# Own-row products of a maximum layer made ahead of time, stored in DRAM and added by an identity product

**Trace summary.** How to read it: one execution, slowest core, us unless ns; L and a number is a source line. 1 busy time by engine, 2 the same in 40 slices (tenths; PEclk the granted TensorE clock), 3 DMA queues, 4 the chain that set the end, 5 groups by cost and what they waited for, 6 DMA issues and landing times.

```text
span 2768.8 us, 32361 instructions
## 1 busy us (share of the span) xinstructions
PE 2002.0 (72%) x10926; PEld 1293.8 (47%) x10926; DVE 1615.6 (58%) x2953; ACT 537.4 (19%) x1100; POOL 1525.2 (55%) x1487
## 2 busy tenths in 40 slices
PE   4999355556725998934999999988999315645465
PEld 3555244444314876512444444435888204534354
DVE  8794666653356776045777777755022555665654
ACT  1344133321124433301101111111012010010100
POOL 0145777777774332257777777700012777777763
PEclk9999555558967999967999999999999557767787
DMA  4335666664437986357777777723333334444452
GB/s 133 121 141 178 175 170 165 169 168 148 142 105 236 333 286 219 129 153 213 227 230 223 224 219 225 223 67 128 99 102 103 97 105 149 124 150 136 141 129 87
DMA packets 245588, 454.98 MB, mean 164 GB/s; under 512 B 118029, under 2 KB 148245, under 8 KB 238642
## 3 DMA queue, kind: packets, MB, share of 16 engines
q0 software_dynamic: 88016, 283.11, 34.7%
q1 hardware_dynamic: 63646, 111.60, 12.0%
q10 hardware_dynamic: 93764, 58.28, 7.0%
HBM read 358.46 MB, written 94.48 MB: 164 GB/s over the span
## 4 chain that ended last, share of the span: by engine, by line
PE 31%; POOL 9%; DVE 6%; DMA 5%; issue 5%; DVEq 1%; ACT 0%; SPq 0%; ACTq 0%
PE ps_o L1387 15%; POOL G L795 9%; PE ps_o L1435 5%; DMA G<-table,idx 4%; PE ps_T L1367 3%; PE ps_T L1370 3%; PE ps_T L1435 2%; DVE acc L1769 2%; DVE H L2191 1%; DMA G<-table_hp,idx 1%; PE ps_o L1512 1%; DVE acc L1775 1%; PE ps_T L1512 1%; DVE acc L1810 1%; PE ps_m L1471 1%
## 5 line engine op out<-in xcount | busy, mean ns | idle before, releaser
L795 POOL DMA_INDIRECT G<-table,idx x832 | 848.2, 1019 | 259.9 <-issue 215.2
L1775 DVE TENSOR_TENSOR acc<-acc,G 128x256 f32 (+1 forms) x832 | 465.2, 559 | 307.5 <-DMA G<-table,idx 171.7
L795 POOL DMA_INDIRECT G<-table_hp,idx x416 | 444.5, 1068 | 165.2 <-issue 83.8
L1387 PE MATMUL ps_o<-x,wreg 128*128 128x512 bf16 x1875 | 410.0, 380 | 4.0 <-DVE x L2050 4.0
L1769 DVE SCALAR_TENSOR_TENSOR acc<-G,wt,acc 128x256 f32 x416 | 201.6, 485 | 219.5 <-DMA G<-table,idx 150.8
L1387 PEld LDWEIGHTS ps_o<-x,wreg 128*128 128x128 bf16 x1875 | 183.8, 98 | 234.1 <-issue 14.3
L1435 PE MATMUL ps_o<-acc,G 128*128 128x256 bf16 x1700 | 265.5, 274 | 0.0
L727 POOL DMA_INDIRECT table<-H,node_of x25 | 24.1, 964 | 316.6 <-ACT H L1128 316.3
L1522 PE MATMUL ps_m<-ident,H 128*128 128x128 f32 x50 | 14.1, 376 | 228.4 <-ACT H L1162 228.4
L1210 PE MATMUL ps_o<-wreg,tile_T 128*128 128x512 f32 x400 | 178.0, 595 | 0.0
L1435 PEld LDWEIGHTS ps_o<-acc,G 128*128 128x128 bf16 x1700 | 167.4, 98 | 20.3
(11 more groups left out here) (296 smaller groups left out, 2939.3 us busy)
## 6 DMA issues: line engine op xcount, KB each, us to landing
table<-G ACTq DMA_DIRECT2D x25, 1024.0 KB, 4.0
wreg<-adj_ranked SPq DMA_DIRECT2D x63, 384.0 KB, 4.5
G<-table,idx POOLq DMA_INDIRECT x832, 2.9
adj<-wreg ACTq DMA_DIRECT2D x13, 800.0 KB, 5.4
adj_ranked<-G SPq DMA_DIRECT2D x25, 416.0 KB, 6.8
G<-adj_ranked SPq DMA_DIRECT2D x25, 416.0 KB, 3.2
wreg<-adj_ranked SPq DMA_DIRECT2D x25, 416.0 KB, 5.8
adj<-acc ACTq DMA_DIRECT2D x12, 800.0 KB, 6.0
```

The lines of the kernel that those rows point to most:

```text
L795: po.indirect_dma_start(out=gathered(width, h, u), out_offset=None, in_=table, in_offset=bass.IndirectOffsetOnAxis(ap=idx[:, kind, r:r + 1 ...
L1387: mm = pe.matmul(sum_bank(j, t)[:, :], piece_of(m, n, z - a)[:, b, (t - a) * P:(t - a + 1) * P], set_part(SETS[j][n - 1 - b], k), start=b ...
L1775: return ve.tensor_tensor(view[:, t, :], view[:, t, :], row, ALU.max if kind == "max" else ALU.add)
```

**Starting point.**

| | before |
|---|---|
| median of 3 runs | 2768.87 us (2765.17 to 2770.3) |
| profiled execution | 2770.66 us, span 2768.8 us, mean granted TensorE clock 0.828 |
| TensorE (PE) busy | 2002.0 us, 72% |
| VectorE (DVE) busy | 1615.6 us, 58% |
| GpSimd (POOL) busy | 1525.2 us, 55% |
| ScalarE (ACT) busy | 537.4 us, 19% |
| DMA | 454.98 MB, mean 164 GB/s |

**Computes.**

```python
def _sage_pool(h, src, dst, n, deg, W_pool, b_pool, W_self, W_neigh, b):
    hp = jax.nn.relu(h @ W_pool + b_pool)
    hmax = jax.ops.segment_max(hp[src], dst, num_segments=n)
    hmax = jnp.where(deg[:, None] > 0, hmax, 0.0)
    return h @ W_self + hmax @ W_neigh + b
def _sage_gcn(h, src, dst, n, deg, W_neigh, b):
    msum = jax.ops.segment_sum(h[src], dst, num_segments=n)
    h_neigh = (msum + h) / (deg + 1.0)[:, None]
    return h_neigh @ W_neigh + b
```

**Change tried.** For q = 4 to 24 (all but the four `DIRECT` tiles) the own-row product and its bias are made on TensorE before the first four tiles' own work (8, 4, 4 and 5 tiles ahead of q = 0, 1, 2, 3). ScalarE copies each over the turned rows in `H`, SyncE stores it to `own_rows` in DRAM. Where the product was multiplied before, the stored result is now read back and added by a product with the float32 identity. The four direct tiles multiply from `H`, which still holds their turned rows. VectorE no longer waits for the stores of the turned rows ahead of the gather; it waits for the new stores ahead of the first sum into `H`.

```diff
+    DIRECT = 4
+    AHEAD = [range(4, 12), range(12, 16), range(16, 20), range(20, T)]
...
-        h_turned = dram("h_turned", [T, P, HID])
+        own_rows = dram("own_rows", [T, P, HID])
...
-            def keep_turned():
-
-                for t in range(T):
-                    sp.wait_ge(L["thp"]["lhs"], t + 1)
-                    sp.dma_start(h_turned[t], H[:, t, :]).then_inc(self_out, 16)
-                sp.wait_ge(self_out, 16 * T)
+            def keep_own():
+
+                for q in range(DIRECT, T):
+                    sp.wait_ge(L["thp"]["out"], T + q - DIRECT + 1)
+                    sp.dma_start(own_rows[q], H[:, tile_at(q), :]).then_inc(self_out, 16)
+                sp.wait_ge(self_out, 16 * (T - DIRECT))

             def self_rows(q):

+                if q < DIRECT:
+                    return
                 w(sp, L["tv"]["mm"], q - 1)
-                sp.dma_start(tile_in[:, q % 2, :], h_turned[tile_at(q)]).then_inc(ranked[2 + q % 2], 16)
+                sp.dma_start(tile_in[:, q % 2, :], own_rows[q]).then_inc(ranked[2 + q % 2], 16)
...
+            def own(q):
+
+                act.wait_ge(L["thp"]["mm"], T + q - DIRECT + 1)
+                act.activation(H[:, tile_at(q), :], ps_o[q % 5][:, :], ACT.Copy).then_inc(L["thp"]["out"], 1)
             for q in range(T):
+                for ahead in AHEAD[q] if q < DIRECT else ():
+                    own(ahead)
...
+            def own_products(q, bank, last=False):
+
+                pe.matmul(bank[:, :], ones_b[:, :], bias_parts[:, 1, :], start=True, stop=False)
+                for k in range(KH):
+                    mm = pe.matmul(bank[:, :], H[:, tile_at(q), k * P:(k + 1) * P], w_y[:, k, :], start=False, stop=last and k == KH - 1)
+                return mm
+
+            def own_ahead(q):
+
+                w(pe, L["thp"]["out"], T + q - DIRECT - 4)
+                own_products(q, ps_o[q % 5], True).then_inc(L["thp"]["mm"], 1)
+
             def pooled_and_y(q):
...
-                pe.matmul(bank[:, :], ones_b[:, :], bias_parts[:, 1, :], start=True, stop=False)
-                pe.wait_ge(ranked[2 + q % 2], 16 * (OWN[2 + q % 2] + q // 2 + 1))
-                for k in range(KH):
-                    pe.matmul(bank[:, :], tile_in[:, q % 2, k * P:(k + 1) * P], w_y[:, k, :], start=False, stop=False)
+                if q < DIRECT:
+                    own_products(q, bank)
+                else:
+                    pe.wait_ge(ranked[2 + q % 2], 16 * (OWN[2 + q % 2] + (q - DIRECT) // 2 + 1))
+                    pe.matmul(bank[:, :], ident[:, :], tile_in[:, q % 2, :], start=True, stop=False)
...
             for q in range(T):
+                for ahead in AHEAD[q] if q < DIRECT else ():
+                    own_ahead(ahead)
                 pooled_and_y(q)
                 set_sums(q // 3 - 1, sums_of(q))
...
             def set_sum(m):

+                if m == 0:
+                    ve.wait_ge(self_out, 16 * (T - DIRECT))
...
-            ve.wait_ge(self_out, 16 * T)
             rounds(2, HID, "max", turns=RI, each_round=beside_max)
```

More of the change, by code:

```diff
@@ L288, in build_gnn @@
         PIECES_BEFORE = [sum(len(pieces(i)) for i in range(j)) for j in range(len(SETS) + 1)]
-        LATER = [-(-PIECES_BEFORE[-1] // 2), PIECES_BEFORE[-1] // 2, -(-T // 2), T // 2]
+        LATER = [-(-PIECES_BEFORE[-1] // 2), PIECES_BEFORE[-1] // 2, -(-(T - DIRECT) // 2), (T - DIRECT) // 2]
         piece = [wreg[:, b * KH * HID // 2:(b + 1) * KH * HID // 2].bitcast(BF16) for b in range(2)]
@@ L637, in _ @@
                     rank_blocks()
-                    keep_turned()
+                    keep_own()
                 if n == 2:
```

**Estimate beforehand.** TensorE paces the steady gather turns, but the gather would take most of its gain: 2769 - 19 (turns) - 3 (last turn) + 2 (stores), about 2749 us, 8 times in 10 between 2735 and 2762 us.

**After the run.** Run time went down by 1.4%.

The changed kernel takes 2731.11 us (median of 4 runs, 2725.96 to 2733.59) against 2768.81 us before (median of 4); the ratio is 0.9863 with a 95% interval of 0.9846 to 0.9881. That is 37.7 us less, nearly twice the 20 us that were forecast.

The account below looks back on a forecast made before the run.

Parts of the forecast that it names:

- TensorE's turn: Steady maximum-gather turns from turn 4: own-row passes and bias out, identity product in; turn falls to about 21.2 us.
- The gather's own pace: Maximum gather, read from first turns at 23.0 us each: steady turn falls from 23.7 to 22.3-23.0 us, making 19 us.
- The work made ahead: First four turns and the pause before: 21 products of about 3.7 us cost little, their 5.5 MB stores about 2 us.
- The last turn: After the gather has ended: loses about 3 us of its 4.73 us outright.
- The rival that would have made the kernel slower: Gather already DMA-limited: stores stretch first turns some 20 us, steady turns gain nothing, about 2786 us; slower given 0.04.

**Why the prediction was wrong.**

The direction was right, the size was not: 2749 us were forecast, within 2735 to 2762, and 2731.11 were measured.

**The main cause of the gain** is that TensorE set the pace of the maximum gather's steady turns and lost 2.63 us in each. Its turn fell from 23.67 to 21.04 us, 19 times, which is 50 us. VectorE's maxima then no longer waited for TensorE's sums, and the gather as a whole, from its first start to its last end, took 567.1 us in place of 605.5. With the identity product put in place of the own-row product alone, and nothing made ahead, the kernel took 2724.37 us against 2769.78 us, in turns of 21.13 us; with the identity product made twice in the changed kernel the turn grew by 0.70 us.

**TensorE's turn** was forecast at 21.2 us, from eight passes (3.43 us together) and the bias product out, two passes of 0.43 us in, and some 0.4 us of ScalarE's copy coming into view. It measured 21.04 us. This step held.

**The gather's own pace** is the step that failed. It was taken from the first turns, in which TensorE waits and two turns took 45.9 us, so 23.0 us each; the forecast let the steady turn fall to 22.3 to 23.0 us only, by 0.9 us on the mean, and gave 19 us for it. The gather all but kept up with 21.04 us. With eight ninths of TensorE's sums left out it took 21.27 us by itself, so it was indeed the next limit, but 1.7 us below the 23.0 us that were read and 1.5 us below the 22.8 us that the sum uses. Part of the error lies in the reading: the next turn of the same trace, from 1287.30 to 1308.09 us, took 20.8 us, and the mean of all three is 22.2 us. The rest is that the first turns were a poor sample of the steady ones, though their gather does the same work: there VectorE has nothing but maxima, and a gather is slower beside a maximum. The gathers between 1205 and 1310 us of the kernel before took 1080 ns each, those of the changed kernel's steady turns 1030 ns. When VectorE's additions were made one column wide too, the steady turns went back to 22.07 us (one run). GpSimd's busy and issue time, 444.5 and 83.8 us over 416 gathers or 20.3 us a turn, was on the page and gave the wider bound; the forecast gave it too little weight.

**The work made ahead** was priced at 2 us, for its stores. Turn 4 began 9.2 us later, 7.8 us of it after the first gather, and not for the stores' traffic: TensorE was idle for 15.1 us before its first tile, then had 5 products to make between two tiles that came 21.5 us apart, began the tile q = 3 5.3 us after its rows were ready, and waited 3.5 us for the first adjacency blocks, whose loads stand behind the last store in SyncE's order. The forecast laid the moved work against the idle time as a whole and not against each gap. The 8, 4, 4 and 5 products, at 3.65 us each in the trace after, are 29.2, 14.6, 14.6 and 18.2 us; the gaps ahead of the first four tiles were 45.4, 12.6, 13.1 and 10.2 us. The second and the fourth of them in the trace before:

```profile
1263.68 1.12 PE L1360 MATMUL ps_m<-ident,acc 128*128 128x128 f32 x4 [12.63 <-DVE acc L1775]
...
1308.09 1.12 PE L1360 MATMUL ps_m<-ident,acc 128*128 128x128 f32 x4 [10.18 <-DVE acc L1775]
```

With the same products one turn earlier, the wait for the adjacency blocks vanished, turn 4 began 7.7 us sooner as counted from the first gather, and the kernel took 2724.39 us.

**The last turn** was forecast 3 us shorter. From its first row to its first sum it took 10.86 us instead of 13.71, 2.9 us less (the whole stretch behind it, some 950 us, is 3.5 us shorter). What the forecast had not seen is the wait ahead of it: TensorE gained on the gather, so it now reaches its last tile sooner and waits 14.03 us for it, and the stretch from turn 23 to turn 24 grew by 5.5 us.

**The rival that would have made the kernel slower**, a gather already at the limit of the DMA engines, did not come about: their share rose from 0.75 to 0.80 and the traffic from 225 to 248 GB/s in the steady turns.

So 50 us from the turns and 3.5 us at the end, less 9.2 us at the start and 5.5 us before the last tile, make the 38.9 us between the two traces. Not settled is what the order of the work made ahead costs in the end: 7.8 us at turn 4 by the traces, 6.7 us by the medians, with intervals that overlap.

**What to carry to other kernels.**

Price the engine that will be next to limit from the stretch in which the change acts, with the neighbours it has there; a stretch where it happens to run free can have another pace. The sum of busy and unavoidable issue time gives a floor, and the forecast should reach from that floor to the observed pace, not lean on the slower of the two. When work is moved into idle time, lay it against each gap by length, and look at what stands behind it in the same queue.

**What the runs showed of the hardware.**

GpSimd's indirect gather takes 0.95 us, or up to 1.46 us when it starts while VectorE combines two tensors of SBUF. Two starts from the changed kernel's timeline show the two cases:

```profile
1416.97 0.68 DVE L2058 TENSOR_TENSOR H<-ps_o,H 128x512 f32<-128x512 f32 x1
...
1417.41 0.95 POOL L799 DMA_INDIRECT G<-table_hp,idx  x1 [0.30 <-issue]
...
1427.58 0.68 DVE L1800 TENSOR_TENSOR acc<-acc,G 128x512 f32 x1
1427.76 1.32 POOL L799 DMA_INDIRECT G<-table_hp,idx  x1 [0.31 <-issue]
```

The first gather starts in the middle of an addition that reads one operand from PSUM and takes 0.95 us. The second starts 0.18 us into a maximum of two SBUF tensors; the maximum ends at 1428.26, the gather at 1429.08, 0.82 us later. Of the 416 gathers of the changed kernel, sorted by what VectorE was running 0.13 us after their start (the work on two SBUF tensors where two records overlap), 202 stood beside a maximum and 102 of these took over 1.05 us; 21 stood beside a subtraction of two SBUF tensors, and 10 of these were as long. 76 stood beside an addition of a whole PSUM bank into `H`, 92 beside nothing and 25 beside other work, and none of these took so long. Each of the 112 long gathers ended 0.81 to 0.82 us after the VectorE instruction that it had met: a gather loses roughly what was left of that instruction, and one that meets only its end loses nearly nothing. With one pass in place of nine in TensorE's sums and VectorE's additions one column wide, 280 stood beside a maximum and 182 were long. So a full-width addition from PSUM takes VectorE's time but shields the gather; with the additions made small the 19 steady turns took 15.1 us more than with the full ones.

The Trainium skill, "SBUF — State Buffer", section "Who interferes with whom", states that a VectorE instruction with two SBUF inputs contends with a GpSimd instruction that reads SBUF, and that one with at most one SBUF input, outside the 2-port performance modes, does not. The trace agrees on both counts, with 102 of 202 and 0 of 76.
